# Two-layer transformer on one core: first feed-forward chunk and first next-layer scores moved into the preceding stage's tail

**Trace summary.** The page is one execution under the profiler, slowest core; times in us unless marked ns, Lnnn a source line. Parts: engine busy times, 40 slices in busy tenths (PEclk is TensorE's granted clock), DMA queues, the critical chain, the costliest instruction groups (busy, mean ns, idle before and its releaser), DMA issues. The chain is left out here.

```text
span 2200.4 us, 45019 instructions
## 1 busy us (share of the span) xinstructions
PE 2133.3 (97%) x14656; PEld 1870.2 (85%) x14656; DVE 1500.1 (68%) x4832; ACT 1093.8 (50%) x2782; POOL 808.3 (37%) x647
## 2 busy tenths in 40 slices
PE   7899999988999999999999999999999999999998
PEld 5677777766899999999999999999999987888886
DVE  4466666665777777777777777778777896333336
ACT  6888877883445434444445445444444443222222
POOL 4544554423434433434335325334344334110011
PEclk9999999999999999999999999999999999999999
DMA  2121001122500000000000001001000001100002
GB/s 91 35 73 49 32 25 39 38 78 106 234 0 20 29 0 19 29 0 19 29 0 19 29 0 41 7 0 48 0 0 19 0 0 29 30 19 29 19 19 76
DMA packets 19834, 73.06 MB, mean 33 GB/s; under 512 B 2625, under 2 KB 3137, under 8 KB 17601
## 3 DMA queue, kind: packets, MB, share of 16 engines
q1 hardware_dynamic: 19776, 72.36, 9.3%
HBM read 55.57 MB, written 16.78 MB: 33 GB/s over the span
## 5 line engine op out<-in xcount | busy, mean ns | idle before, releaser
L1626 ACT ACTIVATE kept_turned_q<-kept_rows 128x512 fp32r<-128x512 f32 x126 | 79.6, 632 | 397.8 <-POOL kept_rows L1430 397.8
L1612 ACT ACTIVATE kept_rows<-kept_rows,a_nmax 128x128 f32<-128x128 f32 (+1 forms) x512 | 227.1, 445 | 63.4 <-DVE a_nmax L1698 62.6
L968 DVE CUSTOM_DVE_ANT_0 kept_weights<-bank,kept_mask 128x256 f32<-128x256 f32 (+1 forms) x512 | 152.0, 353 | 127.8 <-issue 82.2
L1430 POOL TENSOR_TENSOR kept_rows<-kept_rows,kept_weights 128x512 f32<-128x512 f32 x126 | 163.3, 1296 | 190.3 <-DVE kept_weights L49 190.3
L26 PE MATMUL bank<-a_XT_hi,kept_Wq_lo 128*128 (+1 forms) x768 | 214.5, 279 | 0.0
L24 PE MATMUL bank<-a_XT_hi,kept_Wq_hi 128*128 (+1 forms) x768 | 214.4, 279 | 0.0
L25 PE MATMUL bank<-a_XT_lo,kept_Wq_hi 128*128 (+1 forms) x768 | 214.4, 279 | 0.0
L24 PE MATMUL bank<-a_Wo_hi,kept_turned_q 128*128 128x512 f32 x512 | 206.8, 404 | 1.2 <-DVE a_o_lo L1676 1.2
L1808 POOL TENSOR_TENSOR kept_weights<-kept_weights 128x256 f32<-128x256 f32 x63 | 46.5, 737 | 439.5 <-DVE kept_weights L49 439.5
L25 PE MATMUL bank<-a_Wo_lo,kept_turned_q 128*128 128x512 f32 x512 | 201.3, 393 | 0.0
L26 PE MATMUL bank<-a_Wo_hi,a_o_lo 128*128 128x512 f32 x512 | 200.5, 392 | 0.0
(11 more groups left out here) (320 smaller groups left out, 6585.2 us busy)
## 6 DMA issues: line engine op xcount, KB each, us to landing
kept_stage<-w_attn SPq DMA_DIRECT2D x7, 1536.0 KB, 6.1
kept_stage<-w_attn SPq DMA_DIRECT2D x8, 1024.0 KB, 4.9
kept_raw<-w_ffn SPq DMA_DIRECT2D x8, 513.0 KB, 3.5
kept_rows<-xT SPq DMA_DIRECT2D x8, 512.0 KB, 5.9
l_X<-x SPq DMA_DIRECT2D x8, 512.0 KB, 3.8
x<-l_X SPq DMA_DIRECT2D x16, 256.0 KB, 2.0
x2T_hi<-kept_stage SPq DMA_DIRECT2D x8, 512.0 KB, 4.3
x2T_lo<-kept_stage SPq DMA_DIRECT2D x8, 512.0 KB, 5.1
```

Source lines behind the costliest of these rows:

```text
L968: dve.tensor_tensor_reduce(t, src, msk, -SCALE, BIG, ALU.add, ALU.min, nmax[:, st, j:j + 1]).then_inc(masked, 1)
L1430: eng.tensor_tensor(q32[:, hs, :], q32[:, hs, :], tmp[:, hs, :], ALU.add).then_inc(q_rot, 1)
L1612: act.activation(t, t, ACT.Exp, bias=nmax[:, j:j + 1], scale=-1.0, accum_out=rsum[:, j:j + 1]).then_inc(exp_done, 1)
```

**Old kernel.**

- median of 3 runs: 2200.67 us
- profiled execution, its own time: 2202.22 us
- its span: 2200.4 us
- TensorE (PE) busy: 2133.3 us, 97%
- VectorE (DVE) busy: 1500.1 us, 68%
- ScalarE (ACT) busy: 1093.8 us, 50%
- GpSimd (POOL) busy: 808.3 us, 37%
- DMA: 33 GB/s over the span

**Reference program.**

```python
x = _layernorm(x + _L0_attn_ref(x, ...))   # rotary, 32 heads of 16, 8 key heads, causal softmax, Wo
x = _layernorm(x + _L0_ffn_ref(x, ...))    # x @ W_base.T + b, plus 8 LoRA experts of rank 16 weighted by sparsemax
x = _layernorm(x + _L1_attn_ref(x, ...))   # rotary, 32 heads of 128, 8 key heads, causal softmax, wo
x = _layernorm(x + _L1_ffn_ref(x, ...))    # gelu(x @ W1 + b1) @ W2 + b2, 2048 hidden columns
```

**Modification.** Four pieces.

1. Queries: the high and low halves of layer 1's queries are made for tokens 128 to 255 alone (256 columns for two heads in place of 512). The first 128 tokens' scores use the unsplit tile.
2. Layer 0's first batches: `Wo` is split at position 6 of batch 0 in place of 4; `Wb` goes from position 12 of batch 0 to positions 4 and 5 of batch 1, in two halves; `Lb` from position 4 to 9 of batch 1. The load of xT for batch 3 goes ahead of that of `w_lb`.
3. The scores of layer 1's step 0 are issued in layer 0's epilogue, between the last LoRA product and the last transposes.
4. In layer 1's attention tail, the first `W1` group is split, and chunk 0 of the feed-forward's input is transposed and split, into tiles that the attention no longer needs (`Wk`, `Wv`, `Wq`). VectorE takes the statistics of one batch ahead of the last probabilities' split.

```diff
-                act.activation(q[0][:, 2 * i:2 * i + 2, :], q32[:, 2 * i:2 * i + 2, :], ACT.Copy).then_inc(q_hi, 1)
+                act.activation(q[0][:, 2 * i:2 * i + 2, P:S], q32[:, 2 * i:2 * i + 2, P:S], ACT.Copy).then_inc(q_hi, 1)
...
-            eng.tensor_tensor(q[1][:, hs, :], q32[:, hs, :], q[0][:, hs, :].bitcast(F32), ALU.subtract).then_inc(q_lo, 1)
+            eng.tensor_tensor(q[1][:, hs, P:S], q32[:, hs, P:S], q[0][:, hs, P:S].bitcast(F32), ALU.subtract).then_inc(q_lo, 1)
...
+                    if i == 6 and first:
+                        split_late(0)
...
-                    if i == 4 and first:
-                        split_late(0)
-                    if i == 12 and first:
-                        split_late(1)
-                    if i == 4 and second:
-                        split_late(2)
+                    if i in (4, 5, 9) and second:
+                        split_late((4, 5, 9).index(i) + 1)
...
+            def next_scores():
+                wait(pe, k1_parts, 1)
+                wait(pe, vT_copied, 1)
+                for t in range(TT):
+                    mm = pe.transpose(bank[:, 2, tok(t)], vT1[:, tok(t)], ident[:])
+                mm.then_inc(v1_turned, 1)
+                wait(pe, k1_lo, 1)
+                wait(pe, q1_rlo, 2)
+                for h in range(4):
+                    mm = pe.matmul(bank[:, 5, h * P:(h + 1) * P], q32[:, h, 0:P], k32[:, 0:P], start=True, stop=True)
+                mm.then_inc(s1_done, 1)
+                for h in range(4):
+                    mm = product(pe, bank[:, 3 + h // 2, h % 2 * S:(h % 2 + 1) * S], halves(q1, slice(None), h, slice(P, S)), k1)
...
                 lora_up(m, 1)
+                next_scores()
                 turn_x2(m, 0)
                 turn_x2(m, 1)
...
             step(n, b, g, g_rows):
-                scores(n - 1)
+                if not isinstance(n, int) or n >= 2:
+                    scores(n - 1)
...
             values(STEPS - 1, last=True)
+            pe.wait_ge(normed, 2 * TT)
+            pe.wait_ge(v_lo, STEPS)
+            for i in range(2 * TT):
+                for kt in range(KT):
+                    mm = pe.transpose(bank[:, KVB + i, kt * P:(kt + 1) * P], Y[:, i, kt * P:(kt + 1) * P], ident[:])
+                mm.then_inc(x_turned, 1)
             rows(STEPS - 1, G - 1)
...
             softmax(STEPS - 1)
+            act.wait_ge(ffn_in, 32)
+            act.wait_ge(kv_done, STEPS - 1)
+            for f, w in enumerate((Wk, Wv)):
+                ins = act.activation(w[0][:], next_w1(f), ACT.Copy)
+            ins.then_inc(w1_hi, 1)
             turned(STEPS - 1)
             outputs(STEPS - 1)
+            for i in range(2 * TT):
+                act.wait_ge(x_turned, i + 1)
+                act.activation(first_x(0, i), bank[:, KVB + i, :].rearrange("p (k t) -> p k t", k=KT), ACT.Copy).then_inc(x_hi, 1)
...
-            turn(0)
             for c in range(C):
...
-            split_w1(0)
-            turned(0)
             load_b1(0)
             split_w2(0)
             group(0, True)
```

More of the change, by code:

```diff
@@ L88, in layer0 @@
         q32, q1, tmp1, k32, k1 = rotated_views(turned_q, rows, weights)
-        vT_copied, k1_parts, q1_parts, k1_rot, q1_rot, k1_hi, q1_rhi, k1_lo, q1_rlo = handed
+        vT_copied, k1_parts, q1_parts, k1_rot, q1_rot, k1_hi, q1_rhi, k1_lo, q1_rlo, v1_turned, s1_done = handed
         V = sb("V", [P, TT, G, VC])
@@ L176, in stack_queries @@
                 wait(eng, q_parts, 2 * n + 1 + t)
-                wait(eng, q_turned, 8 * n)
+                wait(eng, q_turned, 8 * n - 1 + t)
                 eng.tensor_tensor(Qs[t][:, :, 0], rq[:].unsqueeze(2).to_broadcast([P, H, 2, HD]), tq[:].unsqueeze(2).to_broadcast([P, H, 2, HD]),
@@ L248, in _ @@
             sp.dma_start(xT32[:], xT_in[:, 2]).then_inc(xt_in, 16)
-            sp.wait_ge(w_lo, KT + 2)
+            sp.wait_ge(xs_lo, 3)
+            sp.dma_start(xT32[:], xT_in[:, 3]).then_inc(xt_in, 16)
+            sp.wait_ge(w_lo, KT + 3)
             sp.dma_start(raw[:, 0, 0:D], w_lb).then_inc(raw_in, 16)
@@ L265, in batch @@
                 sp.dma_start(x2T_lo[:, m], x2T[1].bitcast(F32)).then_inc(x2T_stored, 16)
-            sp.wait_ge(w_lo, KT + 3)
+            sp.wait_ge(w_lo, KT + 4)
             for t, src in later:
@@ L270, in _ @@
             sp.wait_ge(later_in, 16 * len(later))
-            batch(0, 1, 3)
+            batch(0, 1, None)
             with sp.Fori(1, B - 3) as m:
@@ L490, in base @@
                 if part == 0:
-                    wait(pe, w_lo, KT + 2)
+                    wait(pe, w_lo, KT + 3)
                     wait(pe, x1_hi, 2 * m + 2)
@@ L510, in lora_up @@
                 wait(pe, hwT_lo, m + 1)
-                wait(pe, w_lo, KT + 3)
+                wait(pe, w_lo, KT + 4)
                 product(pe, bank[:, (F1, F2)[t], :], halves(hwT, slice(None), tok(t)), halves(Lb, slice(None)), False, True).then_inc(z_done, 1)
@@ L650, in project_next @@
                 return mm
+            def next_scores():
[11 more added lines that the diff above has]
+                    mm = product(pe, bank[:, 3 + h // 2, h % 2 * S:(h % 2 + 1) * S], halves(q1, slice(None), h, slice(P, S)), k1)
+                    if h % 2:
+                        mm.then_inc(s1_done, 1)
             def epilogue(m):
@@ L769, in x2_high @@
             def x2_high(m, t):
-                high(x2T[0], x2_turned, 2 * m + 1 + t, x2_hi, (F1, F2)[t], t, [(x2T_stored, 32 * m), (w_lo, KT + 3)])
+                high(x2T[0], x2_turned, 2 * m + 1 + t, x2_hi, (F1, F2)[t], t, [(x2T_stored, 32 * m), (w_lo, KT + 4)])
             def outputs_high(m, t):
@@ L780, in split_late @@
             def split_late(i):
-                dst, src = ((Wo[0][:], raw[:, :, 0:D]), (Wb[0][:], raw[:, :, 0:D]), (Lb[0][:], raw[:, 0, 0:D]))[i]
-                wait(act, raw_in, 16 * i + 16)
+                dst, src, loads = ((Wo[0][:], raw[:, :, 0:D], 1), (Wb[0][:, 0:2], raw[:, 0:2, 0:D], 2), (Wb[0][:, 2:4], raw[:, 2:4, 0:D], 2),
+                                   (Lb[0][:], raw[:, 0, 0:D], 3))[i]
+                wait(act, raw_in, 16 * loads)
                 act.activation(dst, src, ACT.Copy).then_inc(w_hi, 1)
@@ L892, in next_queries_high @@
                 wait(act, q1_rot, i + 1)
-                act.activation(q1[0][:, 2 * i:2 * i + 2], q32[:, 2 * i:2 * i + 2], ACT.Copy).then_inc(q1_rhi, 1)
+                act.activation(q1[0][:, 2 * i:2 * i + 2, P:S], q32[:, 2 * i:2 * i + 2, P:S], ACT.Copy).then_inc(q1_rhi, 1)
             def epilogue(m):
@@ L1239, in split_late @@
             def split_late(i):
-                dst, src, hi = ((Wo[1][:], raw[:, :, 0:D], Wo[0][:]), (Wb[1][:], raw[:, :, 0:D], Wb[0][:]),
-                                (Lb[1][:], raw[:, 0, 0:D], Lb[0][:]))[i]
+                dst, src, hi = ((Wo[1][:], raw[:, :, 0:D], Wo[0][:]), (Wb[1][:, 0:2], raw[:, 0:2, 0:D], Wb[0][:, 0:2]),
+                                (Wb[1][:, 2:4], raw[:, 2:4, 0:D], Wb[0][:, 2:4]), (Lb[1][:], raw[:, 0, 0:D], Lb[0][:]))[i]
                 wait(pool, w_hi, KT + i + 1)
@@ L1327, in next_queries @@
                 wait(pool, q1_rhi, i + 1)
-                pool.tensor_tensor(q1[1][:, hs], q32[:, hs], q1[0][:, hs].bitcast(F32), ALU.subtract).then_inc(q1_rlo, 1)
+                pool.tensor_tensor(q1[1][:, hs, P:S], q32[:, hs, P:S], q1[0][:, hs, P:S].bitcast(F32), ALU.subtract).then_inc(q1_rlo, 1)
             def epilogue(m):
@@ L1361, in _, with attention1 @@
             epilogue(B - 1)
-def attention1(nc, x2, x2T_hi, x2T_lo, w_attn, w_ffn, b2_row, cos, sin, mask, ident, stage, early, rows_t, raw1, b2, Y, x2T_stored, Wk, Wv, Wq, bank, turned_q, turned_k, vT, weights, handed, mhalf):
+def attention1(nc, x2, x2T_hi, x2T_lo, w_attn, w_ffn, b2_row, cos, sin, mask, ident, stage, early, rows_t, raw1, b2, Y, x2T_stored, Wk, Wv, Wq, bank, turned_q, turned_k, vT, weights, handed, mhalf, begun):
     G, HG, HD = 8, 4, 128
@@ L1397, in attention1 @@
         w_hi, wkv_lo, wq0_lo, wq1_lo, wo_lo = sem("w_hi"), sem("wkv_lo"), sem("wq0_lo"), sem("wq1_lo"), sem("wo_lo")
-        kv_done, q_done, v_turned = sem("kv_done"), sem("q_done"), sem("v_turned")
-        s_done, p_turned, o_done, y_done = sem("s_done"), sem("p_turned"), sem("o_done"), sem("y_done")
-        vT_copied, k_parts, q_parts, k_rot, q_rot, k_hi, q_hi, k_lo, q_lo = handed
+        kv_done, q_done = sem("kv_done"), sem("q_done")
+        p_turned, o_done, y_done = sem("p_turned"), sem("o_done"), sem("y_done")
+        vT_copied, k_parts, q_parts, k_rot, q_rot, k_hi, q_hi, k_lo, q_lo, v_turned, s_done = handed
+        w1_hi, w1_lo, x_turned, x_hi, x_lo = begun
         v_hi = sem("v_hi")
@@ L1414, in attention1, with next_w1, first_x @@
         o_part = (Wo, slice(0, HG), 0, QO)
+        def next_w1(f):
+            return raw1[:, 0:2 * KT * P].rearrange("p (k c) -> p k c", k=KT)[:, :, f * P:(f + 1) * P]
+        def first_x(half, i):
+            return Wq[half][:, :, i * P:(i + 1) * P]
```

(69 more changed lines are left out.)

**Predicted.** The prediction took TensorE, busy 97% of the span, to bound the kernel. Gains of 2.4 (feed-forward's start), 2.2 (passage from layer 0) and 1.6 us (first batches) summed to 6.2 us, so 2194.5 us, range 2190.5 to 2199.

**After the run.** Faster: a run takes 0.67% less time than it did.

The changed kernel takes 2187.07 us (median of 4 runs, 2186.04 to 2187.83); the kernel before, run beside it, 2201.61 us (4 runs). The ratio is 0.9933, 95% interval 0.9920 to 0.9945: 14.5 us faster, where 6.2 us were forecast.

A forecast was written before the change was run, and what follows sets the result against it.

The forecast's parts named there:

- TensorE hardly ever waits for them there: All 64 attention steps: halved query splits save ScalarE and GpSimd time, but TensorE rarely waits for them; counted as nothing.
- First batches: Layer 0's start: one of two whole weight splits leaves batch 0 and comes back in halves; gain 1.6 us.
- Passage from layer 0: Layer 0 to attention: one step's scores, 2.55 us, move into the 2.8 us last layer norm wait; counted 2.2 us.
- Feed-forward's start: First W1 split and chunk 0's transposes move into the attention's tail: 3.4 us less 1 us, gain 2.4 us.
- what was feared: Feed-forward's start: ScalarE reaches W2's load wait at once; first gelu and chunk 1's split queue behind it; 1 us off.
- The feared collision: Batch 1's moved splits delay the base product, new scores stall layer 0's last transposes: 5 us each, about 2205 us.

**Why the prediction was wrong.**

The direction held, the size did not: 2194.5 us with a range of 2190.5 to 2199 was forecast, 2187.07 us measured.

**Main cause: the halved query splits, counted as nothing, gave 8.3 us of the 14.5.** With that edit alone the kernel took 2193.73 us against 2202.07 us, and in its trace the stretch between the attention's first and last transposes is 7.8 us shorter. The step that failed was "TensorE hardly ever waits for them there": it asked whether TensorE waits for the queries, not for what stands behind the queries on the same engine. At each of seven starts of a weight group in the attention GpSimd made the low halves of the next Wk and Wv straight after the queries, without a pause, and TensorE waited for them; the halving takes two times about 0.55 us off the subtractions and two times 0.21 us off the waits for ScalarE's copies, and a group's first step (the time between its transposes and those of the step ahead) fell from 20.72 to 19.98 us. With ScalarE's copy put back to full width and GpSimd's half kept, 6.5 of the 7.9 us that the change gained between the attention's first and last transposes stayed: it is mainly GpSimd's queue.

**The wait was on the table and was read too small.** In the trace before, TensorE's recorded waits between 600 and 1800 us come to 4.1 us (3.2 for Wv's low half in 7 waits, 0.9 for the probabilities' low halves in 4), and all of that could have been counted. The true loss was larger still. A matmul of 256 columns is shown 0.28 us long while the next starts 0.12 us later, and idle time is counted only from the end shown; 0.5 us of recorded wait cost 0.74 us of step.

**The last group: VectorE held up by GpSimd.** Steps 59 to 62 of the 64 took 20.36 us in place of 19.87, and the halving removed that too. VectorE's addition of epsilon to two numbers in each partition, before:

```profile
1762.85 0.82 DVE L1754 TENSOR_SCALAR a_veps<-a_mv 128x2 f32<-128x2 f32 x1
```

and GpSimd beside it, in the same trace:

```profile
1762.35 1.29 POOL L1430 TENSOR_TENSOR kept_rows<-kept_rows,kept_weights 128x512 f32<-128x512 f32 x1
```

The tiny operation ends at 1763.67 us, with GpSimd's at 1763.64. In the changed kernel GpSimd's addition ends at 1750.74 us, and the same operation starts at 1750.72 and takes its plain time:

```profile
1749.43 1.31 POOL L1453 TENSOR_TENSOR kept_rows<-kept_rows,kept_weights 128x512 f32<-128x512 f32 x1
...
1750.72 0.17 DVE L1790 TENSOR_SCALAR a_veps<-a_mv 128x2 f32<-128x2 f32 x1
```

With ScalarE's copy put back to full width GpSimd's addition ended 0.25 us after the operation's start, and it took 0.27 us:

```profile
1750.81 1.30 POOL L1453 TENSOR_TENSOR kept_rows<-kept_rows,kept_weights 128x512 f32<-128x512 f32 x1
...
1751.86 0.27 DVE L1790 TENSOR_SCALAR a_veps<-a_mv 128x2 f32<-128x2 f32 x1
```

So, where the two overlap, it ends within about 0.03 us of the addition's end, in all five such steps of both traces. Without the operation altogether the last steps took 20.03 us, and VectorE waited 0.61 us for GpSimd's power a little later: 1.8 of the 2.5 us lost there came back, the rest of the hold-up moved on. The Trainium skill, page SBUF — State Buffer, section Who interferes with whom, says that VectorE and GpSimd share a pair of ports as an exclusive lock, and that `tensor_scalar` can enter the modes that take it. By that rule, the trace agrees: 0.82 us beside a running GpSimd instruction, 0.17 us without.

**First batches: 1.6 us forecast, 4.0 us seen; the reason held, but it was not the whole.** The reason was that one of two whole weight splits leaves ScalarE's queue in batch 0. With the new order of the splits alone TensorE's two longest waits for ScalarE there did fall, from 2.57 to 0.76 us and from 2.44 to 0.85 us, but GpSimd's stacking of the next queries and keys then held it up, with a new wait of 2.0 us and one that grew from 3.0 to 4.0 us. That kernel took 2200.49 against 2202.07 us, with an interval that holds no change as well as the 1.6 us. A one-line looser wait in the same diff, which I had not weighed, lets the stacking of the queries start one turn earlier; with both the kernel took 2197.36 against 2203.69 us, and the 2.0 us wait is gone.

**Passage from layer 0: 2.2 us forecast, 1.7 us seen.** The scores did move into the wait for the last layer norm, which fell from 2.9 to 0.2 us. What I had not counted is that the first projection of the attention now follows at once and waits 3.8 us for V's low half, where another wait of 2.9 us, ahead of the attention's first instruction on TensorE, had stood. In the traces of two variants of the changed kernel, which have the same passage, the gain is 2.7 us, so the size is not sharp.

**Feed-forward's start: 2.4 us forecast, 2.8 us seen, by luck.** Splitting the first W1 group and chunk 0 of the input in the attention's tail was to save 3.4 us, less 1 us since ScalarE then waits for W2's load ahead of chunk 1's split. The W2 load did what was feared, and more. The chain that ended last in the changed kernel passes through it:

```profile
1814.48 3.56 DMA kept_weights<-w_ffn
...
1818.09 1.06 issue
1819.14 1.28 ACT L2055
...
1820.47 0.56 issue
1821.03 0.60 ACT f_XT_hi L2046
...
1821.65 2.50 DVE f_XT_lo L2140 x4
...
1824.19 0.50 PE bank L24
```

ScalarE waits for W2, splits it, loads the table of gelu, and only then copies chunk 1; TensorE waits 2.05 us. The other part is the clock. In the windows view TensorE's granted clock is the third number from the end of each row (stretch, length, busy time of PE, PEld, DVE, ACT and POOL with their instructions, clock, DMA share, GB/s); in the kernel before, in the first hidden products, after TensorE's waits of 1.06 and 2.16 us:

```profile
1831.00:1838.00 7.00, 6.17 (x29) 5.17 (x29) 1.22 (x3) 4.02 (x6) 4.80 (x4) 0.76 0.40 103
```

and in the changed kernel, after one wait of 1.2 us:

```profile
1814.00:1822.00 8.00, 7.32 (x40) 6.13 (x40) 0.56 (x2) 4.11 (x7) 2.80 (x2) 1.00 0.39 131
```

Before, a part of that stretch ran at 1.2 GHz in place of 2.4 (0.43 us from matmul to matmul against 0.23), which stood in the trace and which the forecast did not use. Two more kernels separate the terms. From the last transposes to the first output rows it is 31.95 us before and 29.16 us after. The same view of the kernel before with the query halving alone, which has the old start:

```profile
1821.00:1829.00 8.00, 5.84 (x37) 4.92 (x36) 3.57 (x6) 6.25 (x12) 6.94 (x5) 1.00 0.52 162
```

There it took 30.36 us (1838.16 - 1807.8) at a granted clock of 1.00. And of the changed kernel with ScalarE's copy at full width, which has the new start:

```profile
1818.00:1831.00 13.00, 11.08 (x54) 9.01 (x53) 5.69 (x6) 8.02 (x13) 7.80 (x5) 0.87 0.27 97
```

It took 30.6 us (1834.20 - 1803.6) at 0.87. So the move itself is worth 1.2 to 1.4 us, not 2.4, and the clock 1.4 to 1.6 us, and the clock's share came in one kernel without the move. The other traces agree: 31.9 to 32.0 us in three more kernels with the old start, at 0.95 over this stretch as in the kernel before, and 29.1 us in one more with the new start, at 1.00. TensorE's waits ahead do not tell the two apart: with the query halving alone they are 1.1 and 2.2 us, as before.

**What was not forecast at all: the feed-forward runs slower.** From the first output rows to the end the change loses 2.0 us: some 2.5 us up to the last gelu by the trace, of which the last stores give 0.5 us back (two other traces with the old feed-forward end 0.5 us earlier too, so that part need not be the change's). In the loop over weight groups the products of chunks 1 to 3 start 233.3 ns apart, before 227 to 230 ns; W1 now lies in the attention's Wk and Wv tiles. With XT's low half back in its old place the pace and the time stayed (2186.68 us), so that is not it. W1's tiles alone are not it either, since the products of chunk 0 in the changed kernel use them too and start 228.2 ns apart. The cause is open.

**The feared collision did not happen.** The way to end slower was that GpSimd's low halves of Wb hold up the base product of batch 1 and that the new scores stall the last transposes of layer 0, at 5 us each. No base product waited in batch 1, and the new scores themselves waited 0.5 us for the second half of the queries, ahead of those transposes.

**What to carry to other kernels.**

Ask of a shortened operation not who waits for its result, but what stands behind it in its engine's queue, and whether anything on the critical engine waits for that at the rare places: a weight group's start, a last round with extra work. Waits of half a microsecond that return at every group count in full, and a pipelined engine's recorded idle time understates them. Measure a pace per step and per product, since shares and totals hid a loss of 2.0 us in the feed-forward that the distance from product to product shows at once.

**What the runs showed of the hardware.**

- A VectorE `tensor_scalar` on two numbers in each partition took 0.82 us while GpSimd was in a 1.29 us addition, 0.27 us when it started 0.25 us ahead of that addition's end, and 0.17 us at its end. An aggregate just ahead of it took 0.18 us beside the same addition, and 0.18 us in the last batch, with GpSimd idle.
- TensorE's granted clock can differ at the same passage between kernels that differ elsewhere: 0.76 before and 1.00 with the query halving alone, with the same code and the same waits there, for 1.6 us.
- Products with the same shapes in a feed-forward loop started 227 to 230 ns apart with W1 in one tile of 256 columns, and 233.3 ns apart with W1 in two tiles of 128 columns elsewhere; over 576 products that is 2.5 us. With the same two tiles, and the moving operand as one run of 512 columns in another tile in place of two runs of 256, they started 228.2 ns apart.
